# Perceiver block on one core: the cross-attention's context multiplied unsplit as fp32 pairs on the array's column halves

## The chip, the cores and the metric

The kernel runs on one core of a Trainium2 chip. The metric is the device time of one execution in microseconds (us); before the change it is 1255.86 us, the median of three runs (1255.73 to 1257.26). A time of the trace is counted from the start of the profiled execution's span.

## The reference, cut to what matters

Three blocks follow one another on x of shape (8, 64, 1024): cross-attention to a context of 8 x 1601 rows of 1024 features, causal self-attention of 16 heads, and a mixture of eight experts. The change touches the first block:

```python
q = jnp.einsum('bsd,ed->bse', x, wq)          # x: layer norm of the input
k_new = jnp.einsum('bsd,ed->bse', x, wk)
v_new = jnp.einsum('bsd,ed->bse', x, wv)
k = jnp.concatenate([k_cache, k_new], axis=1)   # k_cache = v_cache = the context
v = jnp.concatenate([v_cache, v_new], axis=1)
attn = jax.nn.softmax(jnp.einsum('bqd,bkd->bqk', q, k) / 32, axis=-1)
out = jnp.einsum('bqk,bkd->bqd', attn, v)
return jnp.einsum('bqd,ed->bqe', out, wo)
```

There is one head of 1024 features. All data is fp32, and there is no mask in this block.

## The kernel before, in words

**The stream of units.** All large operands come from HBM as units of 128 x 2048 fp32 (1 MiB), loaded by SyncE (SP) in one fixed order: 8 units of weights for q and the new keys, 120 units of the cross-attention (the list `ATTENTION`, made by `attention_units`), then the weights of all that follows. For each of the eight batches, called steps here, the list holds seven `keys` units (the context transposed, six full ones and a tail of 65 rows with the 64 new keys) and seven `values` units (the context as it is, six full ones and a tail of 65 rows). They are woven: the keys of step s+1 come ahead of the values of step s. Eight smaller `block` units (weights of the new values, 0.5 MiB) are put in between: three ahead of the keys of step 2, then one after the keys' fifth unit of steps 2 to 6.

**The split.** A unit lands in one of four slots of `raw` or, in the cross-attention, also of two of `raw_more`. ScalarE (ACT) rounds it to fp32r into `hi` (L628), and VectorE (DVE) writes the remainder into `lo` (L940); both have four slots and work up to three units ahead of TensorE (PE). So a product is made of fp32r parts. SP loads the next unit into a slot when DVE has made `lo` of the one that lay there (the wait is in `load`, L425, issued from L426); ACT starts a unit when PE has used the one four before it.

**The scores.** For the context the left operand carries its two parts side by side: `qs` holds the 64 columns of q's hi part and the 64 of its lo part, and so a product (L1549) gives hi rows 0 to 63 and lo rows 64 to 127 of one PSUM tile. A full keys unit has four chunks of 128 features by 512 keys, each multiplied with `hi` and with `lo`: 8 products of 128 x 512. ACT copies one half of the rows to SBUF (`score_rows`), DVE adds the other half and takes the maximum (`score_add`).

**The attended rows.** After the softmax PE turns the weights (`turn_weights`), ACT and DVE split them into hi and lo columns of `pt` (`weights_hi`, `weights_lo`), and a values unit (L1662) is again 8 products of 128 x 512: two chunks of 128 rows by two halves of the 1024 features by `hi` and `lo`, into two banks of PSUM. ACT scales the 128 x 1024 result (`attended`), and PE turns it by 8 products with `twice` (L1597), which also add the two parts. For steps 6 and 7 the new values are added in the same place (L1599); for steps 0 to 5 this is done in six `late` pieces (L1615, L1616) in the last step.

**The order.** Each engine runs its own program through the list: ACT and DVE first make the split of the unit three ahead and then the work of this place in the list. Ahead of it stand the projections of q and the new keys, behind it the output projection (`chunk` with U_WO) and the rest, which the change leaves as they are.

Of the kernel before, what the change touches and what calls it, by code (L numbers as in the profile page):

```python
# [5 lines left out]
F32R = mybir.dt.float32r  # L6
BF16 = mybir.dt.bfloat16
I32 = mybir.dt.int32
ALU = mybir.AluOpType
# [150 lines left out]

class Steps:
# [21 lines left out]
def perceiver_block(nc, x_d, ctx_d, keys_d, tail_d, w_d, wr_d, temp_d, ident_d, rope_d, route_d, count_d, out_d):  # L183
    with ExitStack() as ctx:
# [70 lines left out]
        q_hi_done = sem("q_hi_done")  # L255
        q_split = sem("q_split")
# [6 lines left out]
        pt_hi_done = sem("pt_hi_done")  # L263
        pt_split = sem("pt_split")
# [56 lines left out]
        with ExitStack() as phase:  # L321
# [3 lines left out]
            qs = pb("qs", [P, 2, C, P], F32R)  # L325
            pt = pb("pt", [P, NCH - 1, P], F32R)
# [4 lines left out]
            O = kvs[:, :, :].rearrange("p a n -> p (a n)")  # L331
# [70 lines left out]
        assert len(free) == U_FFN + NE * PER_EXPERT  # L402
        slots, counts, before = landing_slots()
# [83 lines left out]
        def _(pool):  # L487
# [4 lines left out]
            pool.wait_ge(q_split, B)  # L492
# [69 lines left out]
        BLOCK_BANK, LATE_BANK, NEW_V_BANK, NEW_P_BANK = 3, 3, 4, 5  # L562

        def scores_at(j, rows):

            return ps[rows, j, 0:HALF] if j < 3 else ps[rows, 5, TAIL_AT:TAIL_AT + KTAIL + QL]

# [4 lines left out]
        def part(buf, k, kind):  # L572

            whole = raw_of(k) if buf is raw else buf[:, k % RING, :]
# [13 lines left out]

        def tail_parts(buf, k):

            whole = part(buf, k, KEY_LAST)
            if buf is raw:
                return (whole[:, 0:C * KTAIL].rearrange("p (c n) -> p c n", c=C),
                        whole[:, C * KTAIL:].rearrange("p (c n) -> p c n", c=C))
            by_chunk = whole.rearrange("p (c n) -> p c n", c=C)
            return by_chunk[:, :, 0:KTAIL], by_chunk[:, :, KTAIL:]
# [11 lines left out]
        def _(act):  # L608
            def split(k, per=0, i=0, used=None):
# [4 lines left out]
                if kind == KEY_LAST:  # L614
                    act.wait_ge(new_landed, 16 * (ATTENTION[k - U_KEYS0][1] + 1))
                if used:
                    act.wait_ge(*used)
                elif k >= RING:
# [3 lines left out]
                    act.wait_ge(release[name], grows * i + (value - grows) if per else value)  # L622
                if kind == KEY_LAST:
                    (hi_a, hi_b), (raw_a, raw_b) = tail_parts(hi, k), tail_parts(raw, k)
                    act.activation(hi_a, raw_a, ACT.Copy)
                    act.activation(hi_b, raw_b, ACT.Copy).then_inc(hi_done, 1)
                    return
# [67 lines left out]
            def weights_hi(s):  # L695
                for h, (a, e) in enumerate(((0, 8), (8, NCH - 1))):
                    act.wait_ge(pt_ready, 2 * s + h + 1)
                    act.activation(pt[:, a:e, 0:QL], ps[:, 4 + h, 0:(e - a) * QL].rearrange("p (k n) -> p k n", n=QL),
                                   ACT.Copy).then_inc(pt_hi_done, 1)
# [11 lines left out]
            def attended(s):  # L711
                act.wait_ge(o_ready, s + 1)
                act.wait_ge(rinv_ready, s + 1)
                if s > 0:
                    act.wait_ge(ot_ready, s)
                else:
                    for j in range(2):
                        act.wait_ge(kv_stored[j], 16 * 4)
                act.activation(O[:, :], ps[:, 6:8, :].rearrange("p a n -> p (a n)"),
                               ACT.Copy, scale=rinv[:, s % 2:s % 2 + 1]).then_inc(o_norm, 1)  # L720
# [1340 lines left out]
```

## Time and profile before

| what | value |
|---|---|
| median of three runs | 1255.86 us |
| span of the profiled execution, first to last instruction | 1253.8 us |
| what lies around the span, by the median | 2.1 us |
| PE, DVE, ACT busy in the span | 1212.3, 818.8, 632.5 us |
| moved by the DMA engines | 273.00 MB |
| granted TensorE clock, mean over the span | 0.995 of full speed |

The profiled execution's own time is not listed apart; its span with what lies around it is taken as the median. PE's busy time holds the modelled ends of its instructions, so that short waits do not show in it.

### The profile page before, as it was taken

How to read it: one execution, taken by the hardware profiler on the slowest of the kernel's cores; microseconds unless marked ns; L12 is line 12 of the kernel's file. 1: busy time of each engine (PE TensorE's matmuls, PEld its weight loads, DVE VectorE, ACT ScalarE, POOL GpSimd, SP SyncE). 2: the span in 40 equal slices, each digit the busy share in tenths (PEclk: the TensorE clock that was granted, in tenths of full speed). 3: DMA queues.
4: the chain of work that ended last, by engine and by line, in shares of the span. 5: the costliest groups of instructions: out<-in, count | busy, mean ns of one | idle time of the engine just before them, and what ended most of it. 6: DMA issues, size and time to landing. Idle time of an engine off the chain costs nothing.

```text
span 1253.8 us, 19604 instructions
## 1 busy us (share of the span) xinstructions
PE 1212.3 (97%) x7952; PEld 1061.8 (85%) x7952; DVE 818.8 (65%) x1026; ACT 632.5 (50%) x604; POOL 95.7 (8%) x74
## 2 busy tenths in 40 slices
PE   7999999999989999999998999999999999999997
PEld 7888777777768878888887998989898999999895
DVE  7335989989998556563565664747565655656465
ACT  4124979888897423124533345344444444454431
POOL 0010000000000000000000012121111111121202
PEclk9999999999999999999999899999999999999999
DMA  7445999999999625221344476777667677677642
GB/s 291 148 160 186 334 370 360 377 369 361 371 391 330 257 68 188 86 97 35 102 149 164 125 241 171 260 199 229 198 218 208 209 226 209 212 215 232 179 156 34
DMA packets 46873, 273.00 MB, mean 218 GB/s; under 512 B 5880, under 2 KB 6024, under 8 KB 18528
## 3 DMA queue, kind: packets, MB, share of 16 engines
q1 hardware_dynamic: 36768, 243.48, 54.2%
q0 software_dynamic: 10048, 28.71, 9.5%
q8 instruction: 41, 0.67, 0.2%
q14 instruction: 16, 0.13, 0.0%
HBM read 255.92 MB, written 16.25 MB: 217 GB/s over the span
## 4 chain that ended last, share of the span: by engine, by line
PE 83%; DVE 7%; ACT 5%; issue 3%; DMA 1%; POOLq 0%; SPq 0%; ACTq 0%; DVEq 0%
PE ps L1428 23%; PE ps L1429 23%; PE ps L1430 23%; PE ps L1549 6%; DVE lo L940 4%; ACT hi L628 3%; PE ps L1662 2%; PE ps L1913 1%; PE ps L1597 1%; DVE stats L944 1%; PE ps L1498 1%; ACT scores L692 1%; DMA raw<-weights 1%; PE ps L1755 1%; PE ps L1739 1%
## 5 line engine op out<-in xcount | busy, mean ns | idle before, releaser
L940 DVE TENSOR_TENSOR lo<-raw,hi 128x2048 fp32r<-128x2048 f32 (+1 forms) x198 | 443.5, 2251 | 220.2 <-ACT hi L628 217.6
L628 ACT ACTIVATE hi<-raw 128x2048 fp32r<-128x2048 f32 (+1 forms) x198 | 370.5, 1882 | 247.2 <-PE ps L1430 239.6
L1428 PE MATMUL ps<-act_hi,hi 128*128 128x240 f32 (+2 forms) x1232 | 359.4, 292 | 3.9 <-DVE act_lo L966 2.7
L1430 PE MATMUL ps<-act_hi,lo 128*128 128x240 f32 (+2 forms) x1232 | 360.3, 292 | 0.0
L1429 PE MATMUL ps<-act_hi,hi 128*128 128x240 f32 x1024 | 282.4, 276 | 0.0
L1428 PEld LDWEIGHTS ps<-act_hi,hi 128*128 128x128 f32 x1232 | 232.7, 189 | 13.4 <-issue 2.4
L1430 PEld LDWEIGHTS ps<-act_hi,lo 128*128 128x128 f32 x1232 | 233.3, 189 | 6.9
L1429 PEld LDWEIGHTS ps<-act_hi,hi 128*128 128x128 f32 x1024 | 193.1, 189 | 0.3
L1428 PE MATMUL ps<-hi,act_hi 128*128 128x512 f32 x320 | 126.3, 395 | 0.0
L1430 PE MATMUL ps<-hi,act_lo 128*128 128x512 f32 x320 | 124.8, 390 | 0.0
L1429 PE MATMUL ps<-lo,act_hi 128*128 128x512 f32 x320 | 124.6, 389 | 0.0
L905 ACT ACTIVATE xq<-ps 128x240 f32<-128x240 f32 x64 | 23.7, 370 | 161.5 <-PE ps L1430 161.5
L1428 PE MATMUL ps<-hi,h_hi 128*128 128x512 f32 x256 | 101.2, 395 | 0.0
L1429 PE MATMUL ps<-lo,h_hi 128*128 128x512 f32 x256 | 100.9, 394 | 0.0
L1430 PE MATMUL ps<-hi,h_lo 128*128 128x512 f32 x256 | 100.9, 394 | 0.0
L1549 PE MATMUL ps<-hi,qs 128*128 128x512 f32 (+1 forms) x256 | 92.9, 374 | 5.8 <-DVE lo L940 5.8
L1662 PE MATMUL ps<-hi,pt 128*128 128x512 f32 (+1 forms) x208 | 85.4, 411 | 6.4 <-DVE lo L940 5.1
L1549 PE MATMUL ps<-lo,qs 128*128 128x512 f32 (+1 forms) x256 | 89.8, 365 | 0.0
L1662 PE MATMUL ps<-lo,pt 128*128 128x512 f32 (+1 forms) x208 | 82.2, 395 | 0.0
L940 DVE TENSOR_TENSOR lo<-raw_more,hi 128x2048 fp32r<-128x2048 f32 (+2 forms) x38 | 76.7, 2032 | 2.1 <-ACT hi L628 1.9
L1429 PE MATMUL ps<-act_lo,hi 128*128 128x512 f32 (+1 forms) x208 | 77.5, 373 | 0.0
L531 POOL DMA_INDIRECT out<-y,target x32 | 51.8, 1618 | 306.6 <-ACT y L913 304.3
(230 smaller groups left out, 1461.8 us busy)
## 6 DMA issues: line engine op xcount, KB each, us to landing
raw<-weights SPq DMA_DIRECT2D x124, 1024.0 KB, 5.1
raw<-keys SPq DMA_DIRECT2D x36, 1024.0 KB, 6.3
raw<-context SPq DMA_DIRECT2D x31, 1024.0 KB, 8.0
raw_more<-context SPq DMA_DIRECT2D x17, 1024.0 KB
raw_more<-keys SPq DMA_DIRECT2D x12, 1024.0 KB
xq<-x_in SPq DMA_DIRECT2D x4, 512.0 KB, 6.5
raw_more<-weights SPq DMA_DIRECT2D x4, 512.0 KB
new_keys_t<-kvs POOLq DMA_DIRECT2D x8, 256.0 KB, 3.4
```

Source lines behind the costliest of these rows:

```text
L531: pool.indirect_dma_start(out_d.rearrange("t (g d) -> (t g) d", g=2), bass.IndirectOffsetOnAxis(ap=target[0:R, g, n:n + 1], axis=0), y[0:R ...
L628: act.activation(part(hi, k, kind), part(raw, k, kind), ACT.Copy).then_inc(hi_done, 1)
L692: act.activation(S[rows, :], S[rows, :], ACT.Exp, bias=nb[rows, :], scale=SCALE, accum_out=sums[rows, :]).then_inc(p_ready, 1)
L905: act.activation(silu[:, k % 2, :], ps[:, k % 2, 0:CAP], ACT.Silu).then_inc(silu_done, 1)
L940: dve.tensor_tensor(part(lo, k, kind), part(raw, k, kind), part(hi, k, kind), ALU.subtract).then_inc(lo_done, 1)
L944: steps.done(dve.bn_stats(stats[:, t, h, :], x[:, t, h * HALF:(h + 1) * HALF]))
L1428: pe.matmul(out, a_hi, b_hi, start=first, stop=False)
L1429: pe.matmul(out, a_hi, b_lo, start=False, stop=False)
L1430: return pe.matmul(out, a_lo, b_hi, start=False, stop=last)
L1498: pe.matmul(ps[:, bank, 0:P], ident, ident, start=True, stop=True)
L1549: ins = pe.matmul(scores_at(j, slice(0, P)), qs[:, s % 2, cc, :], buf[:, k % RING, c * w:(c + 1) * w], start=(cc == 0 and b == 0), stop=(c ...
L1662: ins = pe.matmul(ps[:, 6 + h, :], pt[rows, kc, :], buf[rows, k % RING, at], start=(kc == 0 and b == 0), stop=(kc == NCH - 2 and b == 1))
```

## The change

The context is no longer split. A keys unit is multiplied as it landed, in plain fp32, with q (64 columns): even chunks of features go to PSUM rows 0 to 63, odd ones to rows 64 to 127, so that consecutive products use the left and the right half of the array's columns, and the existing copy and add join the halves. A values unit is multiplied with unsplit weights of 64 columns; the first 512 features go to rows 0 to 63 and the last 512 to rows 64 to 127 of one bank. A full unit is then 4 products of 128 x 512 instead of 8. The attended rows are scaled as 128 x 512 instead of 128 x 1024 and turned by four whole-array transposes (for steps 6 and 7 by four products with the identity, with the new values added). The splits of q and of the weights go. Only weights and blocks are still split; the counts of `hi_done` and `lo_done` follow that (`nth_split`). SP waits, before it loads into a slot that held a unit of the context, until PE has used that unit. The new keys' landing is waited for by PE.

```diff
+def split_units():
+    context = [U_KEYS0 + n for n, (what, _, _) in enumerate(ATTENTION) if what != "block"]
+    return [k for k in range(U_FFN + NE * PER_EXPERT) if k not in context]
...
-            qs = pb("qs", [P, 2, C, P], F32R)
-            pt = pb("pt", [P, NCH - 1, P], F32R)
+            pt = pb("pt", [P, NCH - 1, QL])
...
+        context_used = {k: free[k] if free[k][0] else free[k + 1] for k in range(U_KEYS0, U_WO) if not is_split(k)}
...
                 last = before[k] if k < len(slots) else k - RING
-                if last >= 0:
-                    sp.wait_ge(lo_done, last + 1 + per * i)
+                if last >= 0 and is_split(last):
+                    sp.wait_ge(lo_done, nth_split(last) + 1 + per * i)
+                elif last >= 0:
+                    name, value = context_used[last]
+                    sp.wait_ge(release[name], value)
...
-            pool.wait_ge(q_split, B)
             pool.wait_ge(o_ready, B)
...
-            def q_hi(s):
-
-                if s >= 2:
-                    act.wait_ge(s_ready, 4 * (s - 1))
-                act.activation(qs[:, s % 2, :, 0:QL], q[:, s, :, :], ACT.Copy).then_inc(q_hi_done, 1)
...
-                act.activation(O[:, :], ps[:, 6:8, :].rearrange("p a n -> p (a n)"),
-                               ACT.Copy, scale=rinv[:, s % 2:s % 2 + 1]).then_inc(o_norm, 1)
+                act.activation(O[:, s % 2, :], ps[:, O_BANK, :], ACT.Copy, scale=rinv[:, s % 2:s % 2 + 1]).then_inc(o_norm, 1)
...
                 for n, (what, b, u) in enumerate(ATTENTION):
-                    split(U_KEYS0 + n + AHEAD)
+                    if is_split(U_KEYS0 + n + AHEAD):
+                        split(U_KEYS0 + n + AHEAD)
...
-            def weights_lo(s):
-                for h, (a, e) in enumerate(((0, 8), (8, NCH - 1))):
-                    dve.wait_ge(pt_hi_done, 2 * s + h + 1)
-                    dve.tensor_tensor(pt[:, a:e, QL:P], ps[:, 4 + h, 0:(e - a) * QL].rearrange("p (k n) -> p k n", n=QL),
-                                      pt[:, a:e, 0:QL], ALU.subtract).then_inc(pt_split, 1)
+            def row_scale(s):
+                dve.wait_ge(pt_copied, 2 * s + 2)
...
-                unit_ready(k)
-                n = 4 if u < 6 else C
-                w = HALF if u < 6 else KTAIL + QL
-                for c in range(n):
-                    cc = 4 * (u % 2) + c
-                    for b, buf in enumerate((hi, lo)):
-                        ins = pe.matmul(scores_at(j, slice(0, P)), qs[:, s % 2, cc, :], buf[:, k % RING, c * w:(c + 1) * w],
-                                        start=(cc == 0 and b == 0), stop=(cc == C - 1 and b == 1))
+                unit_landed(k)
+                if u < 6:
+                    for c in range(4):
+                        cc = 4 * (u % 2) + c
+                        ins = pe.matmul(scores_at(j, half_rows(c)), q[:, s, cc, :], raw_of(k)[:, c * HALF:(c + 1) * HALF],
+                                        start=(cc < 2), stop=(cc >= C - 2))
+                else:
+                    pe.wait_ge(new_landed, 16 * (s + 1))
+                    for first, n, at in ((0, KTAIL, 0), (KTAIL, QL, C * KTAIL)):
+                        for c in range(C):
+                            ins = pe.matmul(ps[half_rows(c), 5, TAIL_AT + first:TAIL_AT + first + n], q[:, s, c, :],
+                                            raw_of(k)[:, at + c * n:at + (c + 1) * n], start=(c < 2), stop=(c >= C - 2))
...
-                for c in range(C):
-                    out = ps[:, 6, c * QL:(c + 1) * QL]
-                    ins = pe.matmul(out, O[:, c * P:(c + 1) * P], twice[:, 0:QL], start=True, stop=(s < LATE))
+                for c in range(4):
+                    out = ps[:, TURNED_BANK, c * P:(c + 1) * P]
+                    of = O[:, s % 2, c * P:(c + 1) * P]
+                    if s < LATE:
+                        ins = pe.transpose(out, of, ident)
+                    else:
+                        pe.matmul(out, of, ident, start=True, stop=False)
...
                     for h in range(2):
-                        at = slice(j * D + h * HALF, j * D + (h + 1) * HALF)
-                        for b, buf in enumerate((hi, lo)):
-                            ins = pe.matmul(ps[:, 6 + h, :], pt[rows, kc, :], buf[rows, k % RING, at],
-                                            start=(kc == 0 and b == 0), stop=(kc == NCH - 2 and b == 1))
+                        at = j * D + h * HALF
+                        ins = pe.matmul(ps[half_rows(h), O_BANK, :], pt[rows, kc, :], raw_of(k)[rows, at:at + HALF],
+                                        start=(kc == 0), stop=(kc == NCH - 2))
```

## Rows read from the trace of the kernel before

**Rows 1.** The page: share of the span by engine.
```profile
span 1253.8 us, 19604 instructions
PE 1212.3 (97%) x7952; PEld 1061.8 (85%) x7952; DVE 818.8 (65%) x1026; ACT 632.5 (50%) x604; POOL 95.7 (8%) x74
```

**Rows 2.** Timeline of PE: the cross-attention's first product, steps 2 and 7, its end.
```profile
108.16 0.39 PE L1549 MATMUL ps<-hi,qs 128*128 128x512 f32 x1
...
169.55 0.47 PE L1549 MATMUL ps<-hi,qs 128*128 128x512 f32 x1 [0.98 <-DVE lo L940]
...
358.12 0.47 PE L1549 MATMUL ps<-hi,qs 128*128 128x512 f32 x1 [0.98 <-DVE lo L940]
...
419.89 0.46 PE L1428 MATMUL ps<-hi,act_hi 128*128 128x512 f32 x1
```

**Rows 3.** Windows: stretch, its length, busy by engine, granted clock, DMA share, GB/s.
```profile
108.00:170.00 62.00, 58.90 (x286) 47.53 (x285) 51.58 (x51) 51.89 (x48) 0.89 (x1) 1.00 0.89 334
170.00:358.00 188.00, 178.46 (x890) 140.48 (x888) 173.52 (x156) 165.50 (x152) 0.00 (x0) 1.00 0.96 366
358.00:420.00 62.00, 58.35 (x349) 49.19 (x350) 54.48 (x48) 49.26 (x45) 0.00 (x0) 1.00 0.83 311
```

**Rows 4.** Waits of SP's queue and of ACT, 108 to 420 us.
```profile
SPq L426 <- DVE lo L940: 242.0, 107, 8.0
...
ACT hi L628 <- PE ps L1430: 35.0, 9, 9.0
...
ACT hi L628 <- DMA raw<-keys: 0.6, 1, 0.6
```

**Rows 5.** Groups of DVE, 170 to 358 us (five steps).
```profile
L940 DVE TENSOR_TENSOR lo<-raw,hi 128x2048 fp32r<-128x2048 f32 x43 | 97.2, 2285 | 12.9 <-ACT hi L628 12.6
L940 DVE TENSOR_TENSOR lo<-raw_more,hi 128x2048 fp32r<-128x2048 f32 x18 | 41.0, 2285 | 0.5 <-ACT hi L628 0.3
```

**Rows 6.** Timeline of PE: one keys unit and the next one's start.
```profile
207.53 0.40 PE L1549 MATMUL ps<-lo,qs 128*128 128x512 f32 x1
...
208.93 0.40 PE L1549 MATMUL ps<-lo,qs 128*128 128x512 f32 x1
209.33 0.50 PE L1549 MATMUL ps<-hi,qs 128*128 128x512 f32 x1
```

**Rows 7.** Timeline of PE: 32 plain fp32 products of the heads' scores, alternating column halves.
```profile
571.44 0.39 PE L1430 MATMUL ps<-hi,act_lo 128*128 128x512 f32 x1
571.76 1.91 PE L1755 MATMUL ps<-qkt 64*64 64x64 f32 x64
573.60 0.50 PE L1428 MATMUL ps<-hi,act_hi 128*128 128x512 f32 x1
573.94 0.39 PE L1429 MATMUL ps<-lo,act_hi 128*128 128x512 f32 x1
```

**Rows 8.** Timeline of PE: 18 plain fp32 products of the whole array (`keep_busy`).
```profile
10.70 4.18 PE L1498 MATMUL ps<-ident 128*128 128x128 f32 x36
```

**Rows 9.** Timeline of PE: a late piece, the turn of step 6, of its weights.
```profile
397.13 0.39 PE L1615 MATMUL ps<-xq,ident 128*128 128x128 f32 x2
...
398.69 0.39 PE L1616 MATMUL ps<-small,new_v 128*128 128x128 f32 x2
399.43 0.43 PE L1597 MATMUL ps<-twice,kvs 128*128 128x64 f32 x2 [0.35 <-ACT kvs L719]
...
403.15 0.43 PE L1561 MATMUL ps<-ident,scores 64*128 64x64 f32 x2
...
404.17 0.33 PE L1575 MATMUL ps<-cols,twice 64*128 64x1 f32 x2
405.43 0.50 PE L1662 MATMUL ps<-hi,pt 128*128 128x512 f32 x1 [0.93 <-DVE pt L1015]
```

**Rows 10.** Windows as in rows 3: a stretch of deep queues, and the next one.
```profile
333.00:342.00 9.00, 9.00 (x48) 7.60 (x46) 6.58 (x11) 5.15 (x5) 0.00 (x0) 1.00 1.02 429
342.00:348.00 6.00, 6.00 (x32) 4.74 (x32) 5.85 (x7) 6.00 (x6) 0.00 (x0) 1.00 0.93 283
```

More of the change, by code:

```diff
@@ L158, in landing_slots, with is_split, nth_split @@
     return slots, counts, before
+def split_units():
+    context = [U_KEYS0 + n for n, (what, _, _) in enumerate(ATTENTION) if what != "block"]
+    return [k for k in range(U_FFN + NE * PER_EXPERT) if k not in context]
+SPLIT = split_units()
+NTH_SPLIT = {k: n for n, k in enumerate(SPLIT)}
+NOT_SPLIT = U_WO - NTH_SPLIT[U_WO]
+assert NOT_SPLIT % RING == 0
+def is_split(k):
+    return k >= U_WO or k in NTH_SPLIT
+def nth_split(k):
+    return NTH_SPLIT[k] if k < U_WO else k - NOT_SPLIT
 class Steps:
@@ L572, in part @@
         def part(buf, k, kind):
-            whole = raw_of(k) if buf is raw else buf[:, k % RING, :]
+            whole = raw_of(k) if buf is raw else buf[:, nth_split(k) % RING, :]
             if kind == KEY_LAST:
@@ L613, in split @@
                 act.wait_ge(at, 16 * (per // RING) * i + value)
-                if kind == KEY_LAST:
-                    act.wait_ge(new_landed, 16 * (ATTENTION[k - U_KEYS0][1] + 1))
                 if used:
                     act.wait_ge(*used)
-                elif k >= RING:
+                elif per:
                     name, value = free[k - RING + per]
                     grows = free[k - RING + 2 * per][1] - value
[L622 to L627, printed above, removed]
+                    act.wait_ge(release[name], grows * i + (value - grows))
+                elif nth_split(k) >= RING:
+                    name, value = free[SPLIT[nth_split(k) - RING]]
+                    act.wait_ge(release[name], value)
                 act.activation(part(hi, k, kind), part(raw, k, kind), ACT.Copy).then_inc(hi_done, 1)
@@ L792, in attention @@
                 assert copied == C
-            for k in range(U_Q, U_KEYS0):
-                split(k + AHEAD)
-                if k == U_KEYS0 - 3:
-                    act.wait_ge(evacuated, O_QK + C)
-                    q_hi(0)
-                    q_hi(1)
+            for k in range(U_Q + AHEAD, U_KEYS0):
+                split(k)
             attention()
@@ L1037, in attention @@
                 for n, (what, b, u) in enumerate(ATTENTION):
-                    split(U_KEYS0 + n + AHEAD)
+                    if is_split(U_KEYS0 + n + AHEAD):
+                        split(U_KEYS0 + n + AHEAD)
                     if what == "keys":
@@ L1068, in _ @@
             for k in range(U_Q, U_KEYS0):
-                split(k + AHEAD)
+                if is_split(k + AHEAD):
+                    split(k + AHEAD)
                 for j in range(2):
@@ L1424, in unit_ready, with unit_landed @@
             def unit_ready(k, per=0, i=0):
-                pe.wait_ge(lo_done, k + 1 + per * i)
+                pe.wait_ge(lo_done, nth_split(k) + 1 + per * i)
+            def unit_landed(k):
+                at, value = landing(k)
+                pe.wait_ge(at, value)
             def three(out, a_hi, a_lo, b_hi, b_lo, first, last):
@@ L1530, in score_block @@
             def score_block(s, u, k):
-                if u == 0:
-                    pe.wait_ge(q_split, s + 1)
+                if u == 0 and s == 0:
+                    pe.wait_ge(evacuated, O_QK + C)
                 j = u // 2
@@ L1593, in turn_o @@
                     pe.wait_ge(new_p_copied, s + 1)
+                if s > LATE:
+                    pe.wait_ge(ot_split, s - LATE)
+                elif s > 0:
+                    pe.wait_ge(early_copied, s)
                 rows = rows_of_step(s)
-                for c in range(C):
-                    out = ps[:, 6, c * QL:(c + 1) * QL]
-                    ins = pe.matmul(out, O[:, c * P:(c + 1) * P], twice[:, 0:QL], start=True, stop=(s < LATE))
-                    if s >= LATE:
-                        ins = pe.matmul(out, new_v[:, s // 2, c * P:(c + 1) * P], late_p[:, (s // 2) % 3, rows],
-                                        start=False, stop=True)
+                for c in range(4):
[5 more added lines that the diff above has]
+                        pe.matmul(out, of, ident, start=True, stop=False)
+                        for h in range(2):
+                            cc = 4 * h + c
+                            ins = pe.matmul(out[:, h * QL:(h + 1) * QL], new_v[:, s // 2, cc * P:(cc + 1) * P],
+                                            late_p[:, (s // 2) % 3, rows], start=False, stop=(h == 1))
                 ins.then_inc(ot_ready, 1)
@@ L1627, in value_block @@
                     at = slice(c * P, (c + 1) * P)
-                    ins = three(ps[:, BLOCK_BANK, :], hi[:, k % RING, at], lo[:, k % RING, at],
+                    ins = three(ps[:, BLOCK_BANK, :], part(hi, k, BLOCK)[:, at], part(lo, k, BLOCK)[:, at],
                                 act_hi[:, c, :], act_lo[:, c, :], c == 0, c == C - 1)
```

83 lines of the change are left out of this document (28 added, 55 removed).

## The prediction

> **What bounds the kernel now.** The page comes first [rows 1]: PE is busy 97% of the span and DVE 65%, which says little, as the change touches one stage. PE's timeline gives that stage [rows 2]: from the first score product at 108.2 us to the output projection at 419.9 us, 311.7 us in three stretches: a head until step 2's keys (61.4 us), five even steps (169.55 to 358.12 us, 37.7 us each) and a tail (61.8 us). By the windows [rows 3], over the five steps DVE is busy 173.5 of 188 us and the DMA engines 0.96 of the time at 366 GB/s; both look full, and the waits decide. SP waits 242 us for DVE's `lo` before it may load, and ACT waits only 0.6 us for landed data, but 35 us for PE to leave a slot of `hi` [rows 4]. So what sets the pace is the loop of ACT, DVE and PE, with DVE closest to its limit: 61 full remainders of 2.285 us are 138 of its 173.5 us [rows 5]. The transfers are paced by it, yet not far from a limit of their own: a step moves 12 MiB of full units, 0.27 + 0.26 + 0.27 MB of tails and new keys and a 0.52 MB block, 13.9 MB, and 13.9 MB in 37.7 us is 369 GB/s.
>
> **The change part by part.** *The splits of the context, q and the weights.* From DVE, the engine closest to its limit, 27.7 of 34.7 us a step go with the full remainders alone (a fifth of the 138 and of the 173.5). What is late next is either PE or the transfers, so both are priced. The block splits stay: half a unit on ACT and half on DVE behind a block's landing, 1.15 us each by half of the 2.285. ACT now waits for that landing in its program, with a score copy and the copy of the turned weights queued behind it; PE needs these only at the tail of the keys, after the block. A PE wait of up to 2.3 us a step can come of it, hidden while transfers set the pace, and otherwise in the step's slack below.
>
> *The products.* Now a full unit is 8 products at 0.233 us (six from 207.53 to 208.93) [rows 6], 1.87 us. After, it is 4 products in plain fp32. No row has one with 512 columns, so it is bounded. A plain fp32 product stands in the trace as two entries: 18 products of `keep_busy` are 36 entries in 4.18 us, 0.112 us each for 128 columns [rows 8], 0.45 us if it grows to 512. The heads' scores [rows 7] are the nearest rows for the halves: 32 products that alternate between column halves, with different moving data, 64 entries in 1.91 us less the last one's 0.22, 0.026 us each for 64 columns. The upper bound is the growth of this row to 512 columns, 0.21 us for each of 8 entries, 1.7 us, or with the 128-column row and two halves at once 4 x 0.45 = 1.79 us. The lower bound is an entry at the pace of one fp32r product, 0.233 us, as both rows may be set by their weight loads: 4 x 0.233 = 0.93 us. That the halves don't overlap at all is the first rival. I take 1.79 us, from the row nearest in columns.
>
> The Trainium skill ("FP8 and Floating Point Precision", TensorE Precision Notes) gives true fp32 four passes through the array. Four passes at the fp32r pace are 0.93 us a product and, with two halves at once, 1.87 us a unit; the sum would be some 3 us longer by it. The two entries a product agree with a product in several passes, but no row here counts them.
>
> PE's step then is: 12 full units 21.5 us; the keys' tail, 32 entries at 0.026, 0.85; the values' tail 0.9; the block, 24 x 0.233, 5.6; the block's turn, four transposes, 0.45; the attended rows' four transposes 0.45 at the 0.112 of rows 8 (before, 16 entries, 1.8); the turned weights 1.3 (403.15 to 404.5) [rows 9]; the new weights 0.3. Together 31.3 us.
>
> Leaving the heads' scores' form of the array costs little in the row: 0.32 us instead of 0.233 from 571.44 to 571.76, and 0.34 behind them [rows 7]. The Trainium skill ("TensorEngine Tiling (Array Packing)", Key Properties) says that a change of the tiling mode drains TensorE, which speaks against halves between whole-array blocks and turns; the row agrees, with 0.1 us a change. Some eight changes a step are 0.8 us; with them PE's step is 32 us.
>
> *The transfers.* Their bytes stay. The bound from one side is the present 366 GB/s [rows 3], 13.9 MB in 37.9 us, that is no gain; from the other a stretch in which loads were queued deep, 429 GB/s [rows 10], 32.4 us. The six raw slots are now given back when PE has used a unit, no longer when DVE has copied it, so that the loads reach six units ahead and not nine; a block holds PE for 5.6 us, about two landings, which six slots cover. The tails and new keys come in small pieces, and the stretch behind the deep one shows 283 GB/s [rows 10]. I take 390 GB/s, a little under the middle: 35.6 us a step, over PE's 32. Five steps give 5 x (37.7 - 35.6) = 10.5 us.
>
> *The head.* There PE is the longer one: 18 full units 32.2, three blocks 16.8, three tails 2.6, turned weights, two block turns and new weights 2.5, and 1.5 for mode changes and the first softmax, an estimate; in all 55.6 against 61.4 us: 5.8 us less. Of the units ahead, the keys' sixth and the tail were loaded before PE's first score product; now they wait for the first two units to be used, at 110 and 112 us, and land while PE is at the first block, which ends near 122.7. This costs nothing as long as the block covers it, 5 us otherwise.
>
> *The tail.* Keys 7 and values 6 and 7 are 18 full units 32.2 and tails 2.7; six late pieces at 1.79 each (397.13 to 398.69 and its last 0.22) 10.7 [rows 9]; the turn of step 6 is 8 entries for the identity and 16 for the new values, 2.7 (3.7 before, 399.43 to 403.15); twice the turned weights and the new ones and a turn 3.7, the wait for step 7's weights 0.9 as now [rows 9]; mode changes 2. Together 54.9 against 61.8 us: 6.9 us less. ACT's scaled copy is half as wide. Behind it stand the output projection's weights: their slots come free as PE uses the last values, and a load and a split stand between that and the first product; I charge 1 us.
>
> *At no cost:* SP's waits take the place of others at the same loads; behind each stand the next loads alone, and PE is who waits for them. POOL loses its wait for the split q, but its wait for the last attended rows comes later anyway. All stages behind move as they are.
>
> **The sum.** 10.5 + 5.8 + 6.9 - 1 = 22.2 us off 1253.8 gives a span of 1231.6; with the 2.1 us around the span, by which the median of 1255.9 lies above it, 1233.7 us.
>
> **The rivals.** *The halves don't overlap* (slower). If two products of 128 rows and 512 columns run one after the other, a unit is 8 x 0.45 = 3.6 us, PE's step 54 us, and the stage follows PE: 16.5 x 5 = 82 us in the steps and some 27 each in head and tail, 1392 us. It decides from about 2.2 us a unit, where PE's step reaches 37.7. For it: no row has two such products with all 128 rows. Against it: in the heads' scores both halves read the same 64 partitions with different data, and the 0.026 an entry is a quarter of the 0.112 of the whole array.
>
> *The transfers stay at 366 GB/s.* Then the five steps give nothing, and head and tail their 12.7 at most: 1243 to 1247 us. For it: 0.96 busy now. Against it: the waits of SP for DVE, and 9 us at 429.
>
> *One pass an entry.* With 0.93 us a unit PE falls away and the transfers alone decide. Head and tail then wait for some 16 MB (six units ahead) and 19.7 MB, 41 and 50.5 us at 390 GB/s or 37 and 46 at 429, the first behind 4 us until the stream starts; with the steps' 10.5 or 26.5 some 37 to 62 us go at the very best, by half of which I allow for PE's waits: 1205 to 1225 us. For it: both fp32 rows may be bound by weight loads. Against it: no row shows it.
>
> *The change does nothing:* only if the ring of six slots makes PE's blocks and the transfers take turns, each step giving back its 2 us and head and tail theirs. Against it: a block is two landings long, and six slots hold more.
>
> **How the numbers follow.** The forecast, with 1220 to 1242, has 0.58; the transfers that stay 0.13; one pass 0.1; no difference 0.04; the halves in turn, or half of that, 0.15. The range of 1210 to 1250 takes in the forecast, the transfers that stay and the slower part of one pass; it leaves out the serial halves, the best of one pass and no difference, together some 0.2. Within 0.2%, about what a measurement of this kernel can tell, is 2.5 us: faster 0.81, same 0.04, slower 0.15.
>
> **What would show it.** In the profile after: the output projection starts near 397 us instead of 419.9; keys units of successive steps stand 35 to 36 us apart; PE's products of the context start in pairs a few ns apart or half-overlapping, a unit in 1.7 to 1.9 us; DVE falls below a third of the five steps; the DMA share stays near 1 at 380 to 410 GB/s; SP waits for PE, and PE for landings. Wrong: a unit over 2.2 us, a granted clock under the 1.00 of rows 3 in the stage, PE waiting for ACT or DVE in the steps, or a GB/s that stays at 366 while PE waits.

## The result and the profile after

The changed kernel takes 1226.13 us (median of four runs, 1225.01 to 1226.73), the one before, in runs beside it, 1256.07 us: a ratio of 0.9759, with a 95% interval of 0.9746 to 0.9773, or 29.9 us less. The forecast was 1233.7 us in a range of 1210 to 1250. The profiled execution has a span of 1224.0 us, against 1253.8.

The page first, the row that answers to [rows 1]:

```profile
span 1224.0 us, 19292 instructions
...
PE 1184.2 (97%) x7992; PEld 950.1 (78%) x7992; DVE 573.9 (47%) x882; ACT 433.7 (35%) x476; POOL 95.3 (8%) x74
```

DVE falls from 818.8 to 573.9 us, ACT from 632.5 to 433.7. PE stays at 97%, which would hide the whole gain from a reader of the shares alone. PE's timeline has the same four places as [rows 2], and the second product group of the output projection:

```profile
108.02 4.08 PE L1538 MATMUL ps<-raw,xq 128*64 128x512 f32 x18
...
163.24 1.03 PE L1538 MATMUL ps<-raw,xq 128*64 128x512 f32 x4
...
335.68 1.08 PE L1538 MATMUL ps<-raw,xq 128*64 128x512 f32 x4 [0.69 <-DMA raw<-keys]
...
390.61 0.47 PE L1419 MATMUL ps<-hi,act_hi 128*128 128x512 f32 x1 [0.40 <-DVE lo L938]
...
395.07 0.50 PE L1419 MATMUL ps<-hi,act_hi 128*128 128x512 f32 x1 [1.49 <-DVE lo L938]
```

The head is 55.2 us (61.4 before), a step 172.4 / 5 = 34.5 us (37.7), the tail 54.9 us (61.8), and what follows the first product of the output projection 833.4 us (833.9). So 6.2, 16.1 and 6.9 us came from the three stretches, and 0.6 us from what lies around them, together 29.8. The windows by these stretches, with the columns of [rows 3]:

```profile
108.00:163.00 55.00, 55.00 (x315) 28.00 (x316) 10.15 (x26) 15.88 (x24) 0.89 (x1) 1.00 0.93 358
163.20:335.70 172.50, 160.59 (x914) 71.79 (x910) 21.38 (x65) 43.07 (x72) 0.00 (x0) 1.00 1.01 396
335.70:390.60 54.90, 53.69 (x344) 28.18 (x345) 10.69 (x22) 13.38 (x23) 0.09 (x1) 1.00 0.98 377
```

In the five steps DVE is busy for 21 us where it was 173.5; PE has 12 us free; the DMA share is 1.01 at 396 GB/s (366 before). By the 13.9 MB a step that the prediction counts, it is 13.9 MB in 34.5 us, 403 GB/s, against 369 before by the same count.

Who waits, from the waits of SP's queue from 108 to 420 us (before: 242.0 us for DVE's `lo` [rows 4]):

```profile
SPq L447 <- PE ps L1538: 165.3, 47, 39.8
SPq L447 <- PE ps L1661: 94.4, 54, 7.7
SPq L447 <- DVE lo L938: 15.4, 8, 3.9
```

and all of PE's own waits in the five steps, 163 to 336 us:

```profile
PE ps L1419 <- DVE lo L938: 6.7, 4, 1.7
PE ps L1538 <- DMA raw<-keys: 4.1, 7, 1.0
PE ps L1538 <- DMA raw_more<-keys: 0.9, 2, 0.5
```

The first is the wait for the split of a block that has just landed. It is longer than the waits for landings, and it raises the question that the experiments begin with: do the transfers set the 34.5 us, or does PE, with that wait in it?

A keys unit shows in the timeline of step 3's scores, its eight entries in one row and the first products that turn weights behind them:

```profile
200.82 1.94 PE L1538 MATMUL ps<-raw_more,xq 128*64 128x512 f32 x8
202.69 0.43 PE L1556 MATMUL ps<-ident,scores 64*128 64x64 f32 x2
```

Four products are eight entries, as [rows 8] had it, and from the first to the start of what follows they take 1.87 us, the change to the next products' form of the array included. In a longer row without one (108.02 above: 18 entries, nine pairs, 4.08 us to the end of the last, which by itself is 0.59) the pairs stand (4.08 - 0.59) / 8 = 0.436 us apart; the starts of the single entries in the trace give 0.429 us a pair, and 6 to 7 ns between the two of a pair in this row. A unit is 4 x 0.429 = 1.72 us.

### The profile page after: what moved, and what is told of

It is laid out like the page before. It is cut to its first block, busy times and chain, and to the rows that moved or that the text cites. A ratio compares the mean times of both kernels' runs of the same rounds, so it can differ in the third digit from the quotient of the medians.

```text
span 1224.0 us, 19292 instructions
## 1 busy us (share of the span) xinstructions
PE 1184.2 (97%) x7992; PEld 950.1 (78%) x7992; DVE 573.9 (47%) x882; ACT 433.7 (35%) x476; POOL 95.3 (8%) x74
## 4 chain that ended last, share of the span: by engine, by line
PE 87%; DMA 6%; DVE 4%; ACT 2%; issue 0%; POOLq 0%; SPq 0%; ACTq 0%; DVEq 0%
PE ps L1419 23%; PE ps L1420 23%; PE ps L1421 23%; PE ps L1661 7%; PE ps L1538 4%; DMA raw<-weights 3%; DMA raw_more<-weights 2%; DVE lo L938 2%; ACT hi L645 1%; PE ps L1912 1%; DVE stats L942 1%; DMA raw_more<-keys 1%; PE ps L1489 1%; PE ps L1544 1%; PE ps L1754 1%; PE ps L1738 1%
## 5 line engine op out<-in xcount | busy, mean ns | idle before, releaser
L938 DVE TENSOR_TENSOR lo<-raw,hi 128x2048 fp32r<-128x2048 f32 (+1 forms) x128 | 288.9, 2258 | 215.6 <-ACT hi L645 213.9
L1419 PE MATMUL ps<-act_hi,hi 128*128 128x240 f32 (+2 forms) x1232 | 360.1, 292 | 10.5 <-DVE lo L938 6.7
L645 ACT ACTIVATE hi<-raw 128x2048 fp32r<-128x2048 f32 (+1 forms) x128 | 241.1, 1887 | 207.0 <-PE ps L1421 184.2
L994 DVE CUSTOM_DVE_ANT_0 scores<-ps,scores 64x512 f32<-64x512 f32 (+1 forms) x32 | 18.9, 590 | 172.6 <-ACT scores L698 172.4
L1538 PE MATMUL ps<-raw,xq 128*64 128x512 f32 x288 | 68.1, 601 | 4.2 <-DMA raw<-keys 4.1
L1419 PEld LDWEIGHTS ps<-hi,act_hi 128*128 128x128 f32 x320 | 60.1, 188 | 15.2 <-DVE lo L938 1.9
L1421 PEld LDWEIGHTS ps<-hi,act_lo 128*128 128x128 f32 x320 | 60.1, 188 | 12.8
L1420 PEld LDWEIGHTS ps<-lo,act_hi 128*128 128x128 f32 x320 | 60.1, 188 | 12.1
```

What stands on the lines that cost most here:

```text
L645: act.activation(part(hi, k, kind), part(raw, k, kind), ACT.Copy).then_inc(hi_done, 1)
L938: dve.tensor_tensor(part(lo, k, kind), part(raw, k, kind), part(hi, k, kind), ALU.subtract).then_inc(lo_done, 1)
L994: dve.tensor_tensor_reduce(out=S[rows, at:at + w], in0=scores_at(j, rows), in1=S[rows, at:at + w], scale=1.0, scalar=LOWEST, op0=ALU.add, ...
L1419: pe.matmul(out, a_hi, b_hi, start=first, stop=False)
L1420: pe.matmul(out, a_hi, b_lo, start=False, stop=False)
L1421: return pe.matmul(out, a_lo, b_hi, start=False, stop=last)
```

## The experiments

Theory A: two column halves at once make the unit 1.72 us; behind that the transfers set the steps' pace, and PE, with a step of its own of 31 to 32 us, has some 3 us to spare. Rival B: PE's chain with its wait for the block's split sets the pace, and the transfers wait for slots. A step's pace is taken as a fifth of the time from the first keys product of step 2 to that of step 7. The times in the table are those of the profiled executions; e3, e8, e11 and e12 were run four or five times, the other experiments once.

| kernel | span | head | a step | tail |
|---|---|---|---|---|
| before | 1253.8 | 61.4 | 37.7 | 61.8 |
| after | 1224.0 | 55.2 | 34.5 | 54.9 |
| e1, seven chunks on one half | 1269.5 | 70.7 | 39.3 | 61.3 |
| e2, more products | 1248.0 | 63.0 | 36.7 | 61.2 |
| e3, seven slots | 1232.8 | 55.2 | 34.4 | 63.9 |
| e4, five slots | 1238.8 | 56.7 | 36.5 | 57.8 |
| e5, half the products | 1224.4 | 51.2 | 35.1 | 55.5 |
| e6, half the bytes | 1206.8 | 55.2 | 31.5 | 53.6 |
| e7, before with half the bytes | 1253.7 | 61.4 | 37.7 | 63.3 |
| e8, block later | 1223.2 | 55.2 | 34.4 | 54.7 |
| e9, without the small pieces | 1217.6 | 55.4 | 33.5 | 53.6 |
| e10, DVE's work kept | 1234.5 | 55.2 | 35.4 | 60.0 |
| e11, seven slots aligned, block later | 1223.6 | 55.2 | 34.6 | 55.3 |
| e12, after again | 1225.5 | 55.2 | 34.4 | 54.8 |

**Do the halves overlap (e1)?** The sum over eight chunks is dealt out 7 to 1 between the halves, instead of 4 to 4:

```diff
-ins = pe.matmul(scores_at(j, half_rows(c)), q[:, s, cc, :], raw_of(k)[:, c * HALF:(c + 1) * HALF],
-                start=(cc < 2), stop=(cc >= C - 2))
+ins = pe.matmul(scores_at(j, half_rows(cc // 7)), q[:, s, cc, :], raw_of(k)[:, c * HALF:(c + 1) * HALF],
+                start=(cc in (0, 7)), stop=(cc >= C - 2))
```

> One column half gets seven of a bank's eight score products, the other half the eighth; values as they are. Theory A (two halves at once give the 1.72 us unit; behind that the transfers set the steps' pace, with some 3 us of PE's time to spare): a pair of score units is seven products one after the other at 2 x 0.429 us, 6.0 us instead of 3.43, so three pairs add 7.7 us to PE's 31 to 32 us a step: steps of 38 to 39.5 us instead of 34.5, head +15, tail +8, 1265 to 1275 us. Rival (four turns of plain fp32 would be that short without any overlap): nothing changes, 1226 us, and products of one half start 0.43 us apart.

It took 1271.5 us, with steps of 39.3 us. PE's timeline of two units of one bank, and what follows:

```profile
219.16 3.62 PE L1538 MATMUL ps<-raw,xq 128*64 128x512 f32 x8 [0.36 <-DMA raw<-keys]
222.62 2.74 PE L1538 MATMUL ps<-raw_more,xq 128*64 128x512 f32 x8
225.29 0.66 PE L1598 MATMUL ps<-ident,kvs 128*128 128x128 f32 x4
```

The same eight entries that took 1.87 us above take 222.62 - 219.16 = 3.46 us when all go to one half, one every 0.43 us; the second unit, which holds the one chunk of the other half, is shorter by two entries that ran beside others. So the overlap is all of the gain of the halves, and without it the change would be a loss: the scores alone, at seven eighths, make it 16 us slower than before (1271.5 against 1255.5 us beside it). The Trainium skill ("TensorEngine Tiling (Array Packing)", Key Properties) says that different tiles can run their products in parallel; the rows agree, at a factor of 3.46 / 1.72 = 2.0.

**How much time has PE to spare in a step (e2, e6)?** e2 gives each full unit two products of 256 columns with zeros for weights, e6 loads only half of each full unit and multiplies that half twice (so its scores and attended rows are made of half of the context):

```diff
 # e2, in the scores; the values likewise
+if c == 2:
+    for h in range(2):
+        pe.matmul(scores_at(j, half_rows(h))[:, 0:HALF // 2], zeros[:, :],
+                  raw_of(k)[:, h * HALF:h * HALF + HALF // 2], start=False, stop=False)
 # e6, in the keys; the values likewise
-load(k, keys_d[b, u])
+load(k, keys_d[b, u, :, 0:2 * HALF], dst=raw_of(k)[:, 0:2 * HALF])
```

> Each full unit gets two more products of 256 columns with zeros for weights, one to each column half: 0.43 us a unit on PE, 5.15 us a step, not a byte more. Theory A (the transfers set the steps' pace, PE's own step is 31 to 32 us): of the 5.15 us some 3 go into PE's spare time, steps of 36 to 37 us, head and tail +7.7 each, since there PE is the longer one: 1240 to 1252 us. Rival B (PE with its waits for the block's split sets the pace, and the transfers wait for slots): all of it shows, steps of 39.5 to 40 us, 1263 to 1270 us.

> Only half of each full unit is loaded, and its products take that half twice, so scores and attended rows are made of half of the context; PE's products keep number and shape. 6.3 MB a step go. Theory A: the transfers need some 19 us a step, PE alone sets the pace: steps of 31 to 32 us by the forecast's sum. Rival B (PE's chain sets the pace already): 34 to 34.5 us.

e2 took 1250.1 us, with steps of 36.7 us, and e6 1208.8 us, with steps of 31.5 us. The windows over the five steps, of e2 and of e6:

```profile
170.00:354.00 184.00, 184.00 (x1156) 89.28 (x1154) 21.37 (x65) 42.52 (x71) 0.00 (x0) 1.00 0.97 375
```

```profile
163.00:320.70 157.70, 157.70 (x912) 71.89 (x910) 21.36 (x65) 42.47 (x71) 0.00 (x0) 1.00 0.74 240
```

In both PE is never idle in the steps, and no wait of PE is listed there. 31.5 is therefore PE's own step, and 31.5 + 5.15 = 36.65 is what e2 shows. Of the 5.15 us that e2 adds, 34.5 - 31.5 = 3.0 went into spare time and 2.2 showed. In the head, where PE was the longer one already, all of it shows (18 units at 0.43 are 7.7 us; 7.8 measured). In the tail 6.3 us show of the 7.7 expected (in e1, 6.4 of 8): there the changed kernel's PE has 1.8 us of waits, which the added products fill. B, which has the whole 5.15 show in a step, falls.

**Does the wait for the block's split cost anything (e8)?** PE multiplies each block one unit of keys later; loads and splits stay.

```diff
 if what == "block":
-    value_block(u, k)
-elif what == "keys":
+    continue
+if what == "keys":
...
+if n > 0 and ATTENTION[n - 1][0] == "block":
+    value_block(ATTENTION[n - 1][2], k - 1)
```

> PE multiplies each block one unit of keys later; loads, copies and splits keep their order, so the split lies further ahead of PE. Theory A (the transfers set the pace, so PE's wait of 1.4 us a step for the block's split costs nothing): steps of 34.2 to 34.5 us, PE waits for landings instead; 1225 to 1227 us. Rival B (that wait is on the path): 1.4 us less a step, 33.1 us, 1217 to 1220 us.

Median 1226.18 us (1225.20 to 1227.37), steps of 34.4 us. PE's waits in the steps, all of them:

```profile
PE ps L1538 <- DMA raw<-keys: 10.0, 9, 1.8
PE ps L1538 <- DMA raw_more<-keys: 0.5, 1, 0.5
PE ps L1661 <- DMA raw_more<-context: 0.3, 1, 0.3
```

The 6.7 us for DVE are gone, and PE waits 10.8 us for landings, where it was 5.0. That is how a wait looks that costs nothing: taken away, it comes back under another name. The 34.5 us are the transfers'.

**Are the transfers at a limit, or held up by slots (e3, e4, e5)?** e3 and e4 set `MORE_RAW` to 3 and to 1, for seven and five slots. e5 leaves out half of each full unit's products, so its sums are over half of their terms, and loads everything:

```diff
-for c in range(4):
+for c in range(2):
     cc = 4 * (u % 2) + c
...
-for j in range(2 if u < 6 else 1):
+for j in range(1):
```

> Seven raw slots instead of six. Theory A (the rate of the transfers is at its limit): steps shorter by 0.5 us at most, the output projection's first products wait less; 1222 to 1226 us. Rival B (the six slots hold the transfers up while PE is at a block): the transfers come near the 429 GB/s of the stretch queued deep, steps of 32.4 to 33.3 us, 1213 to 1220 us.

> Five raw slots instead of six. Theory A (transfers at their limit, a block of 5.6 us is two landings, which five slots still cover): steps of 34.5 to 35.5 us, 1226 to 1232 us. Rival B (slots hold the transfers up): each step waits longer behind its block, 36 to 38 us, 1236 to 1248 us.

> Half of each full unit's products are left out (two of four chunks of the keys, one of two rows of keys' values), so scores and attended rows are sums over half of their terms; all bytes are loaded. PE's step falls by 12 x 0.86 = 10.3 us to some 21 us. Theory A (the transfers set the steps' pace): steps stay at 33.5 to 34.5 us, 13.9 MB at 403 to 415 GB/s, the rest goes into PE's waits for landings; the head and the tail become shorter. Rival B (PE with its waits sets the pace, and the transfers wait for slots): steps fall to 32.4 us, the rate of the deep-queued stretch, or as far as the transfers can follow.

Steps of 34.4 us with seven slots, 36.5 with five, 35.1 with half of the products. The windows over the five steps, of e3, then of e4 with a stretch at a block, then of e5:

```profile
163.60:335.70 172.10, 160.16 (x914) 71.64 (x911) 21.46 (x65) 43.25 (x72) 0.00 (x0) 1.00 1.01 394
```

```profile
165.30:347.60 182.30, 161.88 (x912) 71.33 (x909) 21.38 (x65) 43.10 (x72) 0.00 (x0) 1.00 0.96 381
...
220.00:226.00 6.00, 6.00 (x57) 2.96 (x56) 1.31 (x6) 1.46 (x3) 0.00 (x0) 1.00 0.66 231
```

```profile
159.00:334.60 175.60, 138.23 (x674) 63.22 (x672) 21.38 (x65) 42.72 (x72) 0.00 (x0) 0.81 1.00 397
```

e3 and e5 say the same: neither a seventh slot nor a PE with less to do makes the transfers faster. e5 is the weaker witness, as PE's granted clock fell to 0.81 with the products left out and PE is still busy for 138 us of the 175.6; its 397 GB/s at a share of 1.00 is the reading. Its 35.1 us a step also miss theory A's 33.5 to 34.5: PE waits 12.7 us for the splits of the five blocks, and over the 6 us from each block's start the granted clock is 0.50 to 0.72, so that a block holds its slots longer. That this is the 0.6 us a step is likely and not shown. e4 is a miss of theory A, which had five slots suffice, and lands where rival B had it (36 to 38 us a step): while PE is at a block the DMA share falls to 0.66, and a step takes 2 us longer. So six slots are just enough to carry the transfers over a block, and the forecast's "two landings, which six slots cover" holds with nothing to spare.

The total of e3, a median of 1234.5 us, was in neither expectation. Its steps are as fast as A has them, but the tail is 8.9 us longer. PE's timeline at the output projection:

```profile
399.53 0.76 PE L1419 MATMUL ps<-hi,act_hi 128*128 128x512 f32 x1 [9.34 <-DVE lo L938]
400.09 0.63 PE L1420 MATMUL ps<-lo,act_hi 128*128 128x512 f32 x1
```

The 120 units of the stage are dealt out over the slots in turn. 120 is a multiple of six and of five, and then the last units lie in the extra slots; over seven, the last unit of all lies in slot 0, which the output projection's first weights want next. Those are loaded after the last product, and the three behind them in SP's order with them.

**Seven slots aligned (e11, e12).** The count is shifted by one, so that the last three units lie in the three extra slots, and the block is multiplied later as in e8. e12 is the changed kernel as it is, on the same chip.

```diff
-MORE_RAW = 2
+MORE_RAW = 3
...
-slot = (k - U_KEYS0) % (RING + MORE_RAW)
+slot = (k - U_KEYS0 - 1) % (RING + MORE_RAW)
```

> Seven slots, counted so that the last three units of the stage lie in the three extra ones, and each block multiplied one unit of keys later. Theory A (transfers set the steps' pace; the 8.8 us that seven slots lost at the output projection came from its first weights' slot being the last unit's): steps of 34.3 to 34.5 us as now, the output projection's two waits of 0.8 and 1.7 us shrink, 1223 to 1225 us. Rival: seven slots lose at the output projection for another reason, 1230 us and more.

> The changed kernel itself beside the run with aligned slots, on the same chip: 1225 to 1227 us, with two waits at the output projection of some 0.8 and 1.7 us.

Medians of 1224.34 us (1221.39 to 1225.61) and 1227.20 us (1223.98 to 1228.57), five runs each; against before 0.9744 (0.9731 to 0.9757) and 0.9766 (0.9751 to 0.9781). The waits of PE from 375 to 405 us in e11 are

```profile
PE ps L1419 <- DVE lo L938: 0.8, 1, 0.8
PE ps L1661 <- ACT pt L710: 0.2, 1, 0.2
```

so that of the changed kernel's two waits for the output projection's weights, 0.40 and 1.49 us, one of 0.8 us is left, and of the 8.9 us of e3's tail all but 0.4 are back. e8, with the block later alone, leaves the tail as it was (54.7 us), so it is the shifted count that brings them back, and the cause of e3's loss is thereby shown. The two samples differ by 2.9 us in the median, but their intervals overlap, and in the profiled executions the stage is not shorter in e11 (55.2 + 173.1 + 55.3 = 283.6 us, against 282.2 in e12; its 34.6 us a step lie just above the 34.3 to 34.5 expected). That e11 beats the changed kernel is not settled.

**What held the transfers at 366 GB/s before (e7)?** The kernel before, with half of each full unit loaded (but for the first twelve of the context; the rest of a slot is old data, and everything works on all of it), by the edit of e6.

> The kernel before with half of each full unit loaded (but for the first twelve units of the context); the other half of a slot keeps what lay there, and splits and products work on all of it, so scores and attended rows are of mixed data. ACT, DVE and PE keep their work. If the loop of ACT, DVE and PE set the pace before, steps stay at 37 to 37.7 us. If the transfers at 366 GB/s did, or contention with them, steps fall to DVE's 34.7 us.

A time of 1255.6 us, a span of 1253.7 (1253.8 before) and steps of 37.7 us. The window over the five steps:

```profile
169.30:357.90 188.60, 178.85 (x891) 140.88 (x891) 174.08 (x156) 166.02 (x152) 0.00 (x0) 1.00 0.64 201
```

201 GB/s instead of 366, and not 0.1 us off a step. The 0.96 of [rows 3] was no limit: with the copies, remainders and products as they were, a step takes the same time with little more than half of the bytes. (The tail is 1.5 us longer here and what follows it 1.3 us shorter; why is open, and the steps do not hang on it.)

**What is DVE's part (e10)?** DVE gets a subtraction of each full unit back, with a result that nobody reads; SP waits for it, PE doesn't.

```diff
+def keep(k):
+    at, value = landing(k)
+    dve.wait_ge(at, value)
...
+    dve.tensor_tensor(kept[:, :], raw_of(k), raw_of(k), ALU.subtract).then_inc(kept_done, 1)
...
 if is_split(U_KEYS0 + n + AHEAD):
     split(U_KEYS0 + n + AHEAD)
+elif U_KEYS0 + n + AHEAD in KEPT:
+    keep(U_KEYS0 + n + AHEAD)
```

> DVE gets a subtraction of each full unit back (128 x 2048 from the landed slot into a place that nobody reads), at the place of its program where the split stood, and a slot is given back only when both PE and DVE are done; 27.4 us a step on top of its 5. If the pace of before came from PE's waiting for copy and remainder of each unit, and the transfers set it now, this costs little: steps of 34.5 to 35.5 us, 1226 to 1232 us. Rival: DVE's load by itself slowed things, by holding slots or by contending with the transfers for the memory: steps over 36.5 us, over 1236 us.

1236.8 us, with a head of 55.2, steps of 35.4 and a tail of 60.0 us. One of DVE's groups of subtractions in the steps, 165 to 320 us, and the window over the five steps:

```profile
L1036 DVE TENSOR_TENSOR kept<-raw 128x2048 f32<-128x2048 f32 x37 | 84.8, 2291 | 10.4 <-DMA raw<-keys 7.7 <-DMA raw<-context 1.4
```

```profile
163.90:340.90 177.00, 165.29 (x914) 76.51 (x912) 152.83 (x124) 42.50 (x71) 0.00 (x0) 0.96 0.97 387
```

and, from the waits of PE from 100 to 400 us, the one for the blocks' splits and the one that made the tail longer:

```profile
PE ps L1436 <- DVE lo L944: 9.6, 5, 2.4
PE ps L1636 <- DVE act_lo L1028: 4.2, 1, 4.2
```

The steps came as theory A has them; the total did not (1226 to 1232) and lies where the rival had it (over 1236). In the last step, DVE's remainders of the late pieces stand behind the subtractions, and PE waits there. The 0.9 us a step have two ways to come about. The blocks' splits are later: PE waits up to 2.4 us for one (1.7 in the changed kernel), and in four of the five steps the granted clock is 0.72 over the 6 us from the block's start. In the 6 us behind these four the DMA share falls to 0.67 to 0.82; behind the one block at 1.00 it is 0.99. And slots come free later: SP waits 43.2 us in the five steps for the subtractions before it may load. No run parts the wait, the clock and the slots. So the gain falls apart like this: with DVE nearly as loaded as before (30.6 us a step, 34.7 before), the head keeps its 6.2 us, the steps 5 x 2.3 = 11.5 of 16.1, the tail 1.8 of 6.9. These 19.5 us are what PE and its freedom from the splits give, the other 10 or so what DVE's own free time gives, half of it in the tail.

**What keeps the transfers under 429 GB/s (e9)?** Of the tails and the new keys only one partition's row is loaded, so sums over those keys are of old data:

```diff
-load(k, tail_d[b].rearrange("p c n -> p (c n)"), dst=whole[:, 0:C * KTAIL])
+load(k, tail_d[b].rearrange("p c n -> p (c n)")[0:1, :], dst=whole[0:1, 0:C * KTAIL])
...
-sp.dma_start(whole[:, C * KTAIL:], new_k_d[b]).then_inc(new_landed, 16)
+sp.dma_start(whole[0:1, C * KTAIL:], new_k_d[b][0:1, :]).then_inc(new_landed, 16)
...
-load(k, ctx_d[b, KFULL:KV, :], dst=raw_of(k)[0:KREM, 0:D])
+load(k, ctx_d[b, KFULL:KFULL + 1, :], dst=raw_of(k)[0:1, 0:D])
```

> Of the tails of keys and values and of the new keys only the first partition's row is loaded, so the sums over those keys are of old data; 0.8 of the 13.9 MB a step go, PE's work stays. If the small pieces cost more than their bytes (full units and blocks alone run at 429 GB/s, as in the stretch queued deep), 13.1 MB take 30.5 us and PE's own step of 31.5 us sets the pace: steps of 31.5 to 32 us, and some 14 us off the whole. If every transfer runs at the 403 GB/s of the steps, 13.1 MB take 32.5 us: steps of 32.3 to 33 us, some 10 us off.

1219.6 us, with steps of 33.5 us: neither. The windows of the changed kernel first (a stretch of full units, the one in which the keys' tail and the new keys pass, and the slowest one of a step), then of e9 (the five steps, a stretch at a block, and the slowest one's counterpart):

```profile
203.00:208.00 5.00, 4.73 (x32) 2.00 (x30) 0.00 (x0) 1.03 (x2) 0.00 (x0) 1.00 1.02 414
...
206.70:209.70 3.00, 1.31 (x7) 0.45 (x4) 1.58 (x3) 2.46 (x4) 0.00 (x0) 1.00 1.04 422
...
224.70:227.70 3.00, 3.00 (x16) 1.01 (x14) 0.00 (x0) 0.00 (x0) 0.00 (x0) 1.00 0.99 277
```

```profile
163.80:331.40 167.60, 159.88 (x914) 73.08 (x912) 21.37 (x65) 42.41 (x71) 0.00 (x0) 0.99 0.96 386
...
215.70:218.70 3.00, 3.00 (x25) 1.43 (x25) 0.00 (x0) 0.73 (x2) 0.00 (x0) 1.00 0.41 172
...
224.70:227.70 3.00, 3.00 (x16) 1.01 (x14) 0.00 (x0) 1.23 (x2) 0.00 (x0) 1.00 0.99 378
```

In the changed kernel the DMA engines are busy (0.99) at 277 GB/s for 3 us of a step, and in e9 the counterpart is at 378. By the sizes of the trace's packets it is one kind of small piece alone that is slow. The 256 pieces of 2 KB of the keys' tail and new keys pass at 206 to 210 us, in a window of 422 GB/s. The 65 pieces of 4 KB of the values' tail pass at 223.7 to 227.1 us, and among them packets of 8 KB of full units take 0.47 us in the median, 0.31 over the steps. So it is in all five steps: 258 to 304 GB/s over the 3 to 4 us of a values' tail, 399 to 416 over the keys' tails. Why a load of 65 rows slows the others beside it, no run shows.

What was won there was partly lost at the blocks: in the second 6 us from a block's start the share is 0.55 to 0.91 in e9, 0.95 to 1.00 in the changed kernel. (The 0.41 above is from the worst of the five; ahead of it PE had waited 2.0 us for the block's split, and its granted clock was 0.57 from 209.7 to 212.7 us.) With the transfers ahead of their old pace, six slots seem no longer to carry them over a block. That makes the slots the likely next limit; a kernel with seven slots and no values' tail, which would show it, was not run.

## Why the prediction was right, and where it was off

**The bound of before.** That the loop of ACT, DVE and PE set the pace, with the transfers following it, is shown by e7. The forecast read it from the waits [rows 4] against two shares that looked full, and the waits were right. Which of the three engines was the tightest is not parted; DVE's load alone it was not, as e10 has most of it back at 35.4 us a step.

**The unit.** 1.79 us was taken, 1.72 measured, the two halves at once; PE's step of 32 us with mode changes is 31.5 (e6). The row that it was scaled from, 128 columns of the whole array [rows 8], was the nearest in size, and that the halves overlap came from the heads' scores [rows 7], whose row, grown to 512 columns, gave 1.7, nearer still. The Trainium skill's four passes ("FP8 and Floating Point Precision", TensorE Precision Notes), at the pace of an fp32r product, gave an estimate of 1.87 us; the measured unit is 8% under that.

**The transfers: the step that was mis-sized.** "I take 390 GB/s, a little under the middle" gave 35.6 us a step and 10.5 us; measured are 34.5 us (403 GB/s by the same count) and 16.1 us. It is 5.6 of the 7.6 us by which the forecast is too slow. The two reasons for going under the middle were the shorter reach of the loads and the small pieces. Each is real in part: five slots would have cost 2 us a step (e4), and the values' tail has its stretch at 277 GB/s. But the first stops short of six slots; the second is 3 us in 34.5, while the rest of a step ran at 366 to 431 GB/s, the keys' tail and the new keys among it (422), which the forecast counted with the slow pieces. The Trainium skill ("Perfetto Trace Analysis", Roofline) has a single active core bounded by its 16 DMA engines at about 435 GB/s; the fastest 3 us here, 434 in e9, agree, and a step's mean is 7% under it.

**Head and tail.** 5.8 and 6.9 us were forecast, 6.2 and 6.9 measured. e2 shows the head as PE's, as assumed. That the tail agrees to 0.1 us is in part luck: its sum was PE's work and one wait for weights, 54.9 us, and with half of the bytes (e6) the tail is 53.6; 1.2 us of waits for landings, which the sum had at nothing, make up the difference. e10 adds what the forecast did not say: most of the tail's gain hangs on DVE being free for the late pieces.

**The output projection's weights.** 1 us was charged, and waits of 0.40 and 1.49 us are there. From the first product to the end of step 7's turn it takes 15.5 us, 14.6 before, with the turn itself 0.9 us shorter. Yet all that lies behind the first product became 0.5 us shorter (833.4 against 833.9), so the charge does not show in the total. Why is open: e12, the same kernel, has 834.6 us there, so that half a microsecond is within the scatter.

**The block's split.** "A PE wait of up to 2.3 us a step can come of it, hidden while transfers set the pace": 6.7 us in four waits of the five steps, the longest 1.7, and e8 shows them hidden. As a sign that would prove the forecast wrong the text named "PE waiting for ACT or DVE in the steps". This sign was badly chosen: such a wait tells nothing as long as something else is late behind it.

**The rivals.** Halves in turn: excluded, and e1 shows that its price was real (3.46 us a unit, 3.6 in the text); near 2.2 us a unit, from where it was said to decide, e2 has 2.15 us on PE and is still 5.3 us faster than before (1250.1 against 1255.5). Transfers at 366: excluded. One pass an entry: excluded by the unit. Blocks and transfers that take turns in the ring: not with six slots, but with five it begins.

## What to carry to other kernels

A DMA share near 1 is no limit until a run with fewer bytes says so: 0.96 at 366 GB/s was a queue that waited for others, 1.01 at 396 one that set the pace. Products of 64 columns are worth dealing out to the two halves of the array in turn, one by one; all on one half they cost twice the time (3.46 us a unit instead of 1.72). A ring should be sized by its longest hold, and its count laid so that the last unit of a stage does not lie in the slot that the next stage wants first: a slot more cost 8.9 us here by that alone.

## What the runs showed of the hardware

A long wait of PE can cost more than its length. In e3 PE idled 9.3 us before the output projection's first product, and the window behind that wait is

```profile
399.50:402.00 2.50, 2.47 (x6) 2.02 (x7) 1.05 (x1) 1.41 (x1) 0.00 (x0) 0.50 1.02 426
```

a granted clock of 0.50, the lower of the two levels (1.2 GHz), with products 0.42 us apart (400.09 to 400.51) that stand 0.23 us apart at 1.00. It does not show in e3's total beyond the wait: from the first product on, e3 takes 833.3 us and the changed kernel, which waits 1.49 us in that stretch, 833.4. In e5, where PE waits for landings between fewer products, the clock was 0.81 over the five steps; the transfers' 397 GB/s did not follow it.

A load into 65 rows slows the transfers beside it: 258 to 304 GB/s over each values' tail of the changed kernel's five steps, at a DMA share of 0.99 in the stretch shown under e9 (277 GB/s), with 374 and 426 GB/s in the 3 us ahead of and behind that stretch. In e9, where the tail is one row, the stretch has 378.
